# Graph mixes, scores and attention times v as 64x64 products on four tiles of the array

## The edit

Each mix becomes four 64x64 products for each chunk of 128 columns: two graphs (rows of the array) times two halves of the feature columns (columns of the array). Each graph has a PSUM bank of its own, so a mix writes both banks of a tile. The mixing matrices AT, SB and F shrink from 128x128 with zeros to 128x64, the memsets of zeros go, and k and the transposed attention are no longer spread with zeros. Since the other bank is now read by the remainder, the projections wait for DVE's remainder where they waited for ScalarE's copy. Layer 1's row sums, a 1-column matmul before, come from a multiply-and-sum of DVE on the adjacency by rows.

```diff
+QUADS = ((0, 0), (1, 1), (0, 1), (1, 0))
...
-    AT = sb("AT", [P, TILES, P])
+    AT, An = sb("AT", [P, TILES, C]), sb("An", [P, TILES, C])
...
+    def mixed_at(c, g, k):
+
+        return ps[c][:, g, k * C:(k + 1) * C]
+
+    def mixed(c):
+        return ps[c][:, :, 0:D // 2].rearrange("p g (k j) -> p k g j", j=C)
...
-        def mix(dst, rows, M, k):
-
-            for j in range(k):
-                mm = pe.matmul(dst[:, j * P:(j + 1) * P], rows[:, j * P:(j + 1) * P], M, start=True, stop=True)
+        def mix(c, rows, M):
+
+            for k in range(rows.shape[1] // P):
+                for g, f in QUADS:
+                    cols = slice(k * P + f * C, k * P + (f + 1) * C)
+                    mm = pe.matmul(mixed_at(c, g, k)[halfs[f], :], rows[halfs[g], cols], M[halfs[g], :], start=True, stop=True)
             return mm
...
             if step == "txe":
                 dve.wait_ge(t1h, n)
-                rest(Tl[:, c, 0:D], psA[c], Th[:, c, 0:D]).then_inc(t1_sb, 1)
+                rest(by_graphs(Tl[:, c, 0:D]), mixed(c), by_graphs(Th[:, c, 0:D])).then_inc(t1_sb, 1)
...
             if step == "y1":
-                pe.wait_ge(t1h, n)
...
+                pe.wait_ge(t1_sb, n)
...
             if step == "t2":
                 alone(rc_ok, n)
                 pe.wait_ge(g2_ok, n)
-                mix(psA[c], R[:, c, 0:D], SB[:, t, :], KD).then_inc(t2_psA, 1)
-                mix(psB[c], R[:, c, D:DH], SB[:, t, :], KD).then_inc(t2_psB, 1)
+                mix(c, R[:, c, :], SB[:, t, :]).then_inc(t2_ps, 1)
...
             if step == "t3":
                 alone(af_ok, n)
                 pe.wait_ge(x1_ok, n)
-                pe.matmul(psB[c][:, 0:1], F[:, c, :], ones[:, 0:1], start=True, stop=True)
-                mix(psA[c], R[:, c, D:DH], F[:, c, :], KD).then_inc(t3_ps, 1)
+                mix(c, R[:, c, D:DH], FX[:, c, :]).then_inc(t3_ps, 1)
             if step == "y3":
-                pe.wait_ge(t3h, n)
-                pe.wait_ge(ri_ok, n)
+                pe.wait_ge(t3_sb, 2 * n - 1)
...
             if step == "f":
...
-                dve.tensor_tensor(F[:, c, :], F[:, c, :], AT[:, t, :], ALU.mult).then_inc(af_ok, 1)
+                dve.tensor_tensor_reduce(FJ[:, c, :], FX[:, c, :], An[:, t, :], 1.0, 0.0, ALU.mult, ALU.add, col(c, RSUM)).then_inc(sum_ok, 1)
+                dve.tensor_tensor(FX[:, c, :], FX[:, c, :], AT[:, t, :], ALU.mult).then_inc(af_ok, 1)
...
             if step in ("g0", "g1", "g2"):
                 i = int(step[1])
-                pe.wait_ge(mh[i], n)
+                pe.wait_ge(m_sb[i], n)
...
             if step == "s":
...
-                for i in range(HEADS):
-                    n_, h, y = i >> 2, i >> 1 & 1, i & 1
-                    m, q = 2 * n_ + y, c % 2 * 2 + h
-                    mm = pe.matmul(scores(c)[y * C:(y + 1) * C, n_, :, h * C:(h + 1) * C], QK[:, m, q * C:(q + 1) * C], KB[:, m, q, :, :],
-                                   start=True, stop=True)
+                for m in range(KD):
+                    n_, y = divmod(m, 2)
+                    for h in range(2):
+                        nodes = slice((c % 2 * 2 + h) * C, (c % 2 * 2 + h + 1) * C)
+                        for x, half in enumerate(halfs):
+                            mm = pe.matmul(scores(c)[halfs[y], x, n_, h * C:(h + 1) * C], QK[half, m, nodes], KEYS[half, m, nodes],
+                                           start=True, stop=True)
...
             if step == "ta":
...
-                for h, half in enumerate(halfs):
-                    last = dve.tensor_tensor(AA[half, c % 2, :, h * C:(h + 1) * C].rearrange("p (n m) i -> p n m i", n=2),
-                                             ps[c][half, :, 0:2 * P].rearrange("p n (m i) -> p n m i", m=4),
-                                             CT[half, c, :].unsqueeze(1).unsqueeze(1).to_broadcast([C, 2, 4, C]), ALU.add)
-                last.then_inc(ta_sb, 1)
+                dve.tensor_tensor(AX_[c % 2].rearrange("p (x m) i -> p x m i", x=2), scores(c).rearrange("p x n (y i) -> p x (n y) i", y=2),
+                                  CT[:, c, :].unsqueeze(1).unsqueeze(1).to_broadcast([P, 2, 4, C]), ALU.add).then_inc(ta_sb, 1)
...
             if step == "av":
                 alone(ta_sb, n)
-                for head in range(HEADS):
-                    n_, y, x = head >> 2, head >> 1 & 1, head & 1
-                    mm = pe.matmul(psA[c][x * C:(x + 1) * C, (2 * n_ + y) * P:(2 * n_ + y + 1) * P], H[:, c, head * DHEAD:(head + 1) * DHEAD],
-                                   AA[:, c % 2, (n_ * 2 + x) * 2 + y, :], start=True, stop=True)
+                for m in range(KD):
+                    n_, y = divmod(m, 2)
+                    for h, x in QUADS:
+                        head = 2 * m + x
+                        mm = pe.matmul(mixed_at(c, h, m)[halfs[x], :], H[halfs[h], c, head * DHEAD:(head + 1) * DHEAD],
+                                       AX_[c % 2][halfs[h], (x * 2 + n_) * 2 + y, :], start=True, stop=True)
                 mm.then_inc(av_ps, 1)
...
             elif step == "wo":
-                pe.wait_ge(avh, n)
+                pe.wait_ge(av_sb, n)
```

More of the change, by code:

```diff
@@ L109, in build @@
     HBX = adjacent[:, 2:4, :, :].rearrange("p a c j -> p (a c j)")[:, 0:CH * HX].rearrange("p (c j) -> p c j", j=HX)
-    AT = sb("AT", [P, TILES, P])
+    AT, An = sb("AT", [P, TILES, C]), sb("An", [P, TILES, C])
     F = sb("F", [P, CH, P])
-    An = F[:, :, :].rearrange("p c (g j) -> p (c g) j", g=2)
-    SB = QK[:, KD:2 * KD, :].rearrange("p k j -> p (k j)").rearrange("p (t r) -> p t r", r=P)
+    FX, FJ = F[:, :, 0:C], F[:, :, C:P]
+    SB = QK[:, KD:KD + 2, :].rearrange("p k (a r) -> p (k a) r", r=C)
     per_node = sb("per_node", [P, 11, TILES])
@@ L121, in build @@
     QZ = 24
+    RSUM = 25
     MV, BN, NMX, NB, SUM, REC, RLA = 6, 8, 16, 24, 32, 40, 48
@@ L200, in build @@
     g3_all, bout_all = F[:, :, :].rearrange("p c j -> p (c j)"), QK[:, KD:KD + 2, :].rearrange("p k j -> p (k j)")
-    KB = vectors[:, :].rearrange("p (m q x j) -> p m q x j", m=KD, q=4, x=2)
+    KEYS = vectors[:, 0:2 * D].rearrange("p (m j) -> p m j", m=KD)
+    AX_ = [AA[:, i, 0:HEADS // 2, :].rearrange("p h (a j) -> p (h a) j", a=2) for i in range(2)]
     def T(W, c):
@@ L211, in by_chunk, with wide, by_graphs, pairs_by_graphs @@
         return bank.rearrange("p (k j) -> p k j", k=KD)
+    def mixed_at(c, g, k):
+        return ps[c][:, g, k * C:(k + 1) * C]
+    def mixed(c):
+        return ps[c][:, :, 0:D // 2].rearrange("p g (k j) -> p k g j", j=C)
+    def wide(c, g):
+        return ps[c][:, g, :].rearrange("p (k j) -> p k j", j=C)
+    def by_graphs(W):
+        return W.rearrange("p (k g j) -> p k g j", g=2, j=C)
+    def pairs_by_graphs(W, c):
+        return T(W, c).rearrange("p k (g j) -> p k g j", g=2)
     def EH(c):
@@ L216, in EX @@
     def EX(c):
-        return E[:, c, 0:HEADS // 2, :].rearrange("p (n x) r -> p n x r", n=2)
+        return E[:, c, 0:HEADS // 2, :].rearrange("p (x n) r -> p x n r", n=2)
     def scores(c):
-        return ps[c][:, :, 0:2 * P].rearrange("p n (x r) -> p n x r", x=2)
+        return ps[c][:, :, 0:D // 2].rearrange("p x (n r) -> p x n r", n=2)
     def over_heads(W, c):
@@ L233, in heads @@
         return W.rearrange("p (h d) -> p h d", d=DHEAD)
-    consts_ok, ident0, S_zero, AA_zero, KB_zero, ones_ok = sems("consts_ok ident0 S_zero AA_zero KB_zero ones_ok")
+    consts_ok, ident0 = sems("consts_ok ident0")
     vec_in, cols_ps, cols_sb, bv_ok, v_ps, v_sb, wac_ok = sems("vec_in cols_ps cols_sb bv_ok v_ps v_sb wac_ok")
@@ L252, in build @@
     bn1, mv1, rs1, rc_ok, g2_ok = sems("bn1 mv1 rs1 rc_ok g2_ok")
-    t2_psA, t2_psB, t2hA, t2hB, t2_sbA, t2_sbB, y2_ps, z1 = sems("t2_psA t2_psB t2hA t2hB t2_sbA t2_sbB y2_ps z1")
+    t2_ps, t2hA, t2hB, t2_sbA, t2_sbB, y2_ps, z1 = sems("t2_ps t2hA t2hB t2_sbA t2_sbB y2_ps z1")
     bn2, mv2, rs2, x1_ok, p_ok = sems("bn2 mv2 rs2 x1_ok p_ok")
-    s_ok, sb_ps, tanh_ok, lrelu_ok, exp_ok, af_ok, t3_ps, t3h, ri_ok, t3_sb, y3_ps, z2 = sems(
-        "s_ok sb_ps tanh_ok lrelu_ok exp_ok af_ok t3_ps t3h ri_ok t3_sb y3_ps z2")
+    s_ok, sb_ps, tanh_ok, lrelu_ok, exp_ok, sum_ok, af_ok, t3_ps, t3h, ri_ok, t3_sb, y3_ps, z2 = sems(
+        "s_ok sb_ps tanh_ok lrelu_ok exp_ok sum_ok af_ok t3_ps t3h ri_ok t3_sb y3_ps z2")
     bn3, mv3, rs3, x2_ok = sems("bn3 mv3 rs3 x2_ok")
@@ L349, in _ @@
         sp.dma_start(An[:, :, :], ap["adj"][:, :, :]).then_inc(adj_in, 16)
-        sp.wait_ge(consts_ok, 5)
-        for h, half in enumerate(halfs):
-            sp.dma_start(AT[half, :, half], ap["adj_T"][half, :, :]).then_inc(AT_in, 16)
+        sp.dma_start(AT[:, :, :], ap["adj_T"][:, :, :]).then_inc(AT_in, 16)
         sp.dma_start(mrow[:, :, :, :].rearrange("p t g j -> p (t g j)"), ap["mask_rows"].partition_broadcast(P)).then_inc(masks_in, 16)
@@ L373, in _ @@
         load_x2(0)
-        sp.wait_ge(t2_psB, TILES)
+        sp.wait_ge(t2_ps, TILES)
         load_weights(sp, PLAIN - 1)
```

(77 more changed lines are left out.)

9 lines of the change are left out of this document (2 added, 7 removed).

## The computation

```python
# layer 0: hypergraph convolution, twice (512 -> 1024 -> 512)
H = (adj != 0);  w = adj.reshape(N, -1)[:, :C]
m   = Be[:, :, None] * einsum('nce,nch->neh', H, x @ W.T)
out = Dn[:, :, None] * einsum('nce,neh->nch', H, m) + b
x = layernorm(x + conv2(layernorm(relu(conv1(x)))) + x)
# layer 1: attention from a score of each node
y = x @ w;  s = y @ a;  A = tanh((s_i + s_j) / 8) * 8
A = exp(where(A >= 0, A, 0.1 * A)) * adj
A = A / A.sum(-1) * adj.sum(-1);  x = layernorm(x + A @ x @ w)
# layer 2: three graph convolutions, relu after the first two
h = adj @ (h @ W) + b;  x = layernorm(x + h3)
# layer 3: 8 heads of 64
attn = softmax(q @ k.T * scale) * LA + LG * adj + LD * exp(-adj)
x = layernorm(x + (attn @ v) @ W_out + b_out)
```

## Baseline

| | |
|---|---|
| time, median of 3 runs | 376.87 us |
| span of the profiled execution, slowest core | 373.8 us |
| TensorE busy | 363.0 us (97%), 2223 instructions |
| weight loads (PEld) | 312.5 us (84%) |
| DVE busy | 253.8 us (68%) |
| ScalarE busy | 138.2 us (37%) |
| GpSimd busy | 95.2 us (25%) |
| spans of the 8 cores | 369.2 to 373.8 us |

### Its profile

The page is one execution under the profiler, slowest core; times in us unless marked ns, Lnnn a source line. Parts: engine busy times, 40 slices in busy tenths (PEclk is TensorE's granted clock), DMA queues, the critical chain, the costliest instruction groups (busy, mean ns, idle before and its releaser), DMA issues.

```text
span 373.8 us, 5905 instructions; the slowest of 8 cores (369.2 to 373.8 us)
## 1 busy us (share of the span) xinstructions
PE 363.0 (97%) x2223; PEld 312.5 (84%) x2223; DVE 253.8 (68%) x482; ACT 138.2 (37%) x338; POOL 95.2 (25%) x135
## 2 busy tenths in 40 slices
PE   8999989999999999999999999999999999999994
PEld 6787868888888887888888999888888889899883
DVE  3658999977696878997655764389546475341885
ACT  2616435221332353643423335444421230463620
POOL 1105023414043187991000640002051101000021
PEclk9589999999999999999999999999999999999999
DMA  7985310052000235233310100000100000000002
GB/s 172 306 275 135 114 57 0 2 197 83 3 29 2 77 118 200 87 111 104 92 30 28 46 1 2 2 0 30 42 2 0 30 2 29 0 3 0 2 31 84
DMA packets 12419, 23.61 MB, mean 63 GB/s; under 512 B 2259, under 2 KB 3171, under 8 KB 12390
## 3 DMA queue, kind: packets, MB, share of 16 engines
q1 hardware_dynamic: 11776, 22.29, 18.8%
q10 hardware_dynamic: 614, 0.93, 0.9%
HBM read 19.02 MB, written 4.19 MB: 62 GB/s over the span
## 4 chain that ended last, share of the span: by engine, by line
PE 96%; ACT 1%; DVE 1%; issue 0%; POOL 0%; POOLq 0%; DVEq 0%
PE ps L947 19%; PE ps L948 19%; PE ps L951 18%; PE ps L941 13%; PE ps L1095 4%; PE ps L1097 4%; PE ps L1096 4%; PE ps L1105 2%; PE ps L1119 2%; PE ps L1002 2%; PE ps L1011 1%; PE ps L1015 1%; PE ps L1018 1%; PE ps L1113 1%; PE ps L983 1%; ACT vectors L611 1%
## 5 line engine op out<-in xcount | busy, mean ns | idle before, releaser
L421 POOL TENSOR_SCALAR sm<-sm 128x1 f32<-128x1 f32 x40 | 14.1, 352 | 211.5 <-DVE sm L723 172.3
L635 DVE TENSOR_TENSOR Tl<-ps,Th 128x512 fp32r<-128x512 f32 x72 | 48.1, 682 | 25.4 <-ACT Th L599 9.2
L947 PE MATMUL ps<-W2h,Th 128*128 128x512 f32 x96 | 38.7, 403 | 0.7 <-ACT Th L565 0.7
L948 PE MATMUL ps<-W2l,Th 128*128 128x512 f32 (+1 forms) x100 | 37.9, 382 | 0.0
L947 PE MATMUL ps<-W1h,Th 128*128 128x512 f32 x80 | 31.8, 397 | 0.0
L948 PE MATMUL ps<-W1l,Th 128*128 128x512 f32 x80 | 31.2, 390 | 0.0
L423 POOL TENSOR_TENSOR sm<-sm,mhalf 128x1 f32<-128x1 f32 x40 | 25.5, 637 | 3.3
L581 ACT ACTIVATE R<-R 128x512 f32<-128x512 f32 x16 | 10.0, 632 | 40.5 <-DVE R L839 40.5
L951 PE MATMUL ps<-W2h,Tl 128*128 128x512 f32 x96 | 24.4, 389 | 0.0
L616 ACT ACTIVATE E<-E,sm 128x64 f32<-128x64 f32 x64 | 21.3, 336 | 6.3 <-DVE sm L876 6.3
L839 DVE TENSOR_TENSOR R<-ps,E 128x512 f32<-128x512 f32 x16 | 10.8, 689 | 17.1 <-PE ps L951 14.3
(11 more groups left out here) (219 smaller groups left out, 941.6 us busy)
## 6 DMA issues: line engine op xcount, KB each, us to landing
X<-in_x SPq DMA_DIRECT2D x8, 256.0 KB, 5.5
E<-in_L_W SPq DMA_DIRECT2D x4, 512.0 KB, 7.2
x<-R SPq DMA_DIRECT2D x8, 256.0 KB, 2.3
X<-x SPq DMA_DIRECT2D x8, 256.0 KB, 3.0
out<-E SPq DMA_DIRECT2D x7, 256.0 KB, 2.0
E<-in_L_W1T SPq DMA_DIRECT2D x3, 512.0 KB, 10.1
E<-in_L_Wqkv SPq DMA_DIRECT2D x2, 768.0 KB, 4.4
AA<-in_L_W2T SPq DMA_DIRECT2D x2, 512.0 KB, 13.4
```

Source lines behind the costliest of these rows:

```text
L421: pool.tensor_scalar(col(c, VE), col(c, MV + 1), eps, None, ALU.add).then_inc(ve, 1)
L635: return dve.tensor_tensor(lo, full, hi.bitcast(F32), ALU.subtract)
L947: pe.matmul(dst, hi[k], W[0][k], start=k == 0, stop=False)
L948: pe.matmul(dst, hi[k], W[1][k], start=False, stop=False)
```

## Measured

The edit cost 2.0% of the run time.

The kernel after the change took 383.4 us (median of 5 runs, 381.61 to 384.06); the kernel before took 373.65 to 376.87 us beside it. The ratio is 1.0198, with a 95% interval of 1.0147 to 1.0249: about 7 us slower. That it is slower is clear of the noise; that it is slower by 2% or more isn't. In some executions one die of cores ran at a lower clock than the other and the time was longer; the ratios, and the times given from here on, leave those out.

The account below looks back on a forecast made before the run. The prediction took TensorE to bound the kernel nearly everywhere. From 376.9 us it took 23.5 us of TensorE savings and added 5 us for tiling switches and 3 us for waits: 361.9, say 361 us, range 349 to 378.

Parts of the forecast that it names:

- What bounds the kernel: Whole kernel: TensorE bounds it nearly everywhere, busy for 363.0 of 373.8 us, with the chain that ended last 96% TensorE.
- What the array gives back: Mixes at 18 ns a record save 18 us, attention times v 3, scores 1, row sums 1.5: together 23.5 us.
- 5 us for entering and leaving the tiling: Some 45 mixes now enter and leave a tiling, at about 0.1 us more each: 5 us added.
- The way to the slower side: Mixes: serialized weight loads leave 5 us saved; switches cost 11, late remainders 3: 386 us; chance 0.11 of over 2% slower.
- the 3 us for new waits: Layers 0 and 1: projections also wait for DVE's 0.68 us remainder, and DVE becomes the next limit: 3 us added.
- the 18.5 us that I had net: Array work on TensorE: 23.5 us saved less 5 us for entering and leaving the tiling.

## Looking back

### Why the prediction was wrong

The forecast was 361 us, within 349 to 378; the kernel took 383.4 us against 376.87.

- **What bounds the kernel: right.** TensorE was busy for 363.0 of 373.8 us before, and the losses show as TensorE waiting or running slower.
- **What the array gives back: right in size, a little low.** I had put a 64-column record at 18 ns and all savings at 23.5 us, less 5 us for entering and leaving the tiling. A mix of four chunks went from 0.89 to 0.62 us, way out included, and the sum by the trace is about 22 us. The way to the slower side, 27 ns a record if weight loads follow one another, didn't come true. (Its 27 ns had no row either: the 64x64 products of the kernel before passed 14 records in 0.55 us, 39 ns each.)
- **The step that failed: the 3 us for new waits.** I charged 3 us for projections that now wait for DVE's remainder as well as for ScalarE's copy, and for DVE's pace. TensorE's idle time rose by 21.5 us, and 14.3 us of its waits end with the remainder. The price isn't the 0.68 us of the operation, it is where the remainder stands in DVE's order: at 152.45 us TensorE began to wait 2.77 us for one that stood behind two other steps of DVE and a late copy. (The copy alone would have held it for 1.6 us, so the 14.3 us aren't all the later start's.) **The main cause of the slowdown is this later start.** Put alone into the kernel before, with its full-array mixes, it took that kernel from 375.8 to 383.3 us (ratio 1.024), the time of the whole change; moved back alone on the tiled mixes it gave about 9 us (ratio to before 1.0337 without and 1.0103 with the early start, both with the remainder taken from SBUF and so zero, which let GpSimd hold up some of them, so the 9 us are no exact price). The wait comes from the two banks: each graph's product has its own bank, so the remainder reads the bank that the projection writes. The Trainium skill, "TensorEngine Tiling (Array Packing)", Restrictions and Gotchas, says that different row tiles cannot access the same PSUM bank at the same time; no run here put two into one.
- **The step that was missing, and the largest part of the miss: a saving on TensorE isn't passed on in full.** I took 23.5 us off the span one for one, since the chain was 96% TensorE. With half of the mixing chunks left out of the kernel before, some 23 us of TensorE went and the time fell by about 10 us, to 364 and 366 us. The other engines had kept up with little to spare in layers 0 and 1, where DVE was busy for 33 of 35 us in one stretch, and in that run each of them now releases TensorE somewhere. The Trainium skill, the same page, section Performance Considerations, warns that after a fourfold speedup of TensorE the PSUM copy may become the bottleneck. The trace after the change agrees in part: the remainder, which reads PSUM, ends 14.3 us of TensorE's waits, but DVE as a whole was busy for only 64% of the span and ScalarE for 35%. With the chunks left out, the waits were small ones for many different results. DVE's own load is a part of it: about 9 us less of it in layer 0 gave 2 to 4 us after the change and nothing before.
- **A cost I left out: the clock.** The mean granted clock fell from about 0.992 to 0.973 (medians of the cores), and 1.9% of 379 us is 7 us of full speed, some of it inside idle time. It isn't simply the price of the waits for the remainder. In the kernel before with only the later start the clock stayed at 0.988 to 0.998, and on tiles with the early start, where the projections' first matmuls waited only 0.3 us for the remainder, it was 0.952 to 0.979. (With the 64-column mixes on the full array it was 0.977 to 0.992 without the later start and 0.967 to 0.984 with it, so the later start can have some part.) In that one execution the cores took 370.4 us at 0.979 to 378.6 us at 0.952, and the slowest core is the measured time. After the change TensorE waited 1.5 us near 31 us for two vectors in the second bank of a mix, then 0.96 us for a remainder, with little work between; the records behind were 0.42 us apart instead of 0.23. Moving the vectors away gave no sure gain (ratio 1.0153 instead of 1.0198, intervals overlap), since the wait for the remainder took their place.

In sum, some 22 us lie between the forecast and the result. About 12 us of them are the part of the array's 22 us that wasn't passed on (estimated from the 10 of 23 us above), about 5 us are what the later start cost beyond the 3 us charged, and about 7 us are the clock; the array itself gave 3.5 us more than the 18.5 us that I had net. The clock's part is read from the profile and no run isolates it, what lowers it in the kernel on tiles stays open, and the parts may not simply add. The runs settle which cause alone makes a slowdown of this size, and also that taking it back alone doesn't make the change a gain. An order of steps made anew for the shorter mixes wasn't tried.

### What to carry to other kernels

When a faster step needs another buffer layout, ask first which wait the layout moves: here a second bank moved the start of every projection from the copy to the remainder, and that alone cost as much as the whole change. When TensorE is full but the others are not far behind in a fixed order, don't count on the whole of what is taken off it: here 10 of 23 us came through. A cheap test ahead of such a change is to put only its waits into the old kernel, and to leave work out of the old kernel to see what a saving is worth.

### What the runs showed of the hardware that wasn't expected

An fp32 product with 128x128 weights took the same time for 64 moving columns as for 128: 128 records were busy for 16.1 and 16.2 us. With 64x64 weights on four tiles, 512 records of the same mixes took 10.6 us:

```profile
L941 PE MATMUL ps<-AT,R 128*128 128x64 f32 x128 | 16.1, 277 | 0.4 <-ACT R L581 0.4
...
L941 PE MATMUL ps<-AT,R 128*128 128x128 f32 x128 | 16.2, 276 | 0.0
...
L943 PE MATMUL ps<-AT,R 64*64 64x64 f32 x512 | 10.6, 223 | 1.2 <-ACT R L590 1.2
```

So the moving columns didn't set the time of the old mixes. The Trainium skill, "TensorE: Matmul & The Clock Gate", Part 2, says that the throughput of a matmul is "purely `N cycles`", and also that the time of a weight load scales with its columns. By the first alone the short mixes would have taken half, which the measurement contradicts; the second fits the runs, though none isolates the load.

The clock after a stop, in the windows of the kernel after: the columns are the stretch and its length, then busy us and count of TensorE, its weight loads, DVE, ScalarE and GpSimd, then the granted clock, the DMA share and GB/s. TensorE was busy for 1.67 of the 4 us from 30 to 34 us, and in the next 4 us it was at the lower of its two levels (0.50, which is 1.2 GHz) while it was busy all but 0.14 us.

```profile
30.00:34.00 4.00, 1.67 (x51) 1.09 (x49) 3.59 (x7) 3.02 (x7) 2.30 (x2) 0.94 0.99 274
34.00:38.00 4.00, 3.86 (x9) 3.08 (x10) 3.56 (x12) 2.80 (x6) 1.11 (x3) 0.50 0.17 33
38.00:42.00 4.00, 4.00 (x14) 3.10 (x14) 1.37 (x3) 0.00 (x0) 0.00 (x0) 0.70 0.35 96
```

Operations of DVE with both inputs in SBUF were held up by GpSimd. In the kernel on tiles with the early start two of 128x64 elements took 2.42 and 2.37 us instead of 0.23 us while GpSimd subtracted 128x1024 elements (2.36 and 2.35 us), and TensorE waited 3.12 us for what came of them. Taken from SBUF, five of 48 remainders lasted 0.86 to 1.86 us beside such work, where the median was 0.68 us; of the 72 that read PSUM after the change none took over 0.69 us.
